# One core, attention and routed experts: the second stage turned into 32 equal steps, softmax sums from key tiles added on GpSimd

**Profiler page.** One profiled execution on the slowest core, in us unless ns is written; L12 is line 12 of the kernel. 1 busy time (PEld: TensorE's weight loads), 2 busy tenths in 40 slices (PEclk: granted clock), 3 DMA queues, 4 the chain that ended last, 5 costly groups with the idle time before them and its releaser, 6 DMA issues.

```text
span 1508.6 us, 25778 instructions
## 1 busy us (share of the span) xinstructions
PE 1382.6 (92%) x9192; PEld 863.6 (57%) x9192; DVE 859.8 (57%) x2626; ACT 372.8 (25%) x745; POOL 418.7 (28%) x712
## 2 busy tenths in 40 slices
PE   5999989878999999999999999999999999999996
PEld 4777777664446644754474457545654574466444
DVE  6777677753464565556464656455645474637461
ACT  2222121101332124123312321242133303230321
POOL 0455454441331124023302320242023202221321
PEclk9999999979999999999999999999999999999997
DMA  6232323163764265526553546363637264661532
GB/s 209 97 112 84 112 84 126 43 205 125 223 221 116 84 224 192 177 66 217 161 183 98 192 144 183 98 210 127 185 126 235 75 184 144 227 172 46 192 92 32
DMA packets 140090, 219.66 MB, mean 146 GB/s; under 512 B 18640, under 2 KB 85968, under 8 KB 139936
## 3 DMA queue, kind: packets, MB, share of 16 engines
q1 hardware_dynamic: 123824, 192.28, 36.6%
q0 software_dynamic: 16144, 25.74, 9.4%
HBM read 184.30 MB, written 33.98 MB: 145 GB/s over the span
## 4 chain that ended last, share of the span: by engine, by line
PE 53%; issue 14%; DVE 7%; ACT 4%; DMA 1%; DVEq 0%; POOL 0%; ACTq 0%; SPq 0%
PE ring L56 15%; PE ring L1164 6%; PE ring L1105 6%; PE ea L1059 6%; PE eb L1149 6%; PE eb L1059 5%; DVE peak L985 3%; PE ring L1111 2%; ACT prob L896 2%; PE ring L1090 1%; ACT shift_t L921 1%; PE sum_bank L1129 1%; DVE ring L985 1%; PE o_bank L1129 1%; PE ring L1173 1%
## 5 line engine op out<-in xcount | busy, mean ns | idle before, releaser
L794 POOL TENSOR_TENSOR pool_idle<-pool_zero 128x1 f32<-128x1 f32 x264 | 70.7, 268 | 876.9 <-PE ea L1048 344.8
L985 DVE CUSTOM_DVE_ANT_0 ring<-ring,mask 128x384 f32<-128x384 f32 (+3 forms) x512 | 233.5, 522 | 73.9 <-issue 73.8
L896 ACT ACTIVATE prob<-ring 128x512 f32<-128x512 f32 (+1 forms) x384 | 170.9, 532 | 127.9 <-PE ring L1111 127.9
L1090 PE MATMUL ring<-qk 32*128 32x128 f32 (+3 forms) x1024 | 153.2, 469 | 15.1 <-ACT prob L896 13.0
L949 DVE SCALAR_TENSOR_TENSOR he<-he,ea 128x384 f32<-128x384 f32 x32 | 17.7, 554 | 241.6 <-ACT he L879 241.6
L76 POOL DMA_INDIRECT slots<-entry,row_u x128 | 134.6, 1052 | 37.3 <-issue 37.2
L992 DVE RECIPROCAL by_cos<-sum_bank 128x512 f32<-128x512 f32 x32 | 107.2, 3350 | 48.9 <-PE sum_bank L1129 48.9
L1090 PEld LDWEIGHTS ring<-qk 32*128 32x128 f32 x1024 | 80.6, 184 | 67.9 <-issue 34.1
L1105 PE MATMUL ring<-qk 32*128 32x512 f32 (+3 forms) x1024 | 104.9, 471 | 12.0 <-ACT shift_t L921 10.7
L1059 PE MATMUL ea<-wgu,xeT 128*64 128x384 f32 x512 | 107.7, 499 | 2.7 <-DMA wgu<-in_w_up 2.0
L1059 PE MATMUL eb<-wgu,xeT 128*64 128x384 f32 x512 | 104.5, 486 | 0.0
(11 more groups left out here) (163 smaller groups left out, 2523.0 us busy)
## 6 DMA issues: line engine op xcount, KB each, us to landing
wgu<-in_w_gate SPq DMA_DIRECT2D x64, 768.0 KB, 8.1
wgu<-in_w_up SPq DMA_DIRECT2D x64, 768.0 KB, 9.8
wdn<-in_w_down SPq DMA_DIRECT2D x64, 768.0 KB
x_in<-in_x SPq DMA_DIRECT2D x8, 1024.0 KB, 6.0
xn_rows<-xn SPq DMA_DIRECT2D x8, 1024.0 KB, 4.3
out_rows<-y_out SPq DMA_DIRECT2D x32, 256.0 KB, 2.0
x_rows<-xn_rows SPq DMA_DIRECT2D x8, 1024.0 KB, 8.7
out_rows<-prob POOLq DMA_DIRECT2D x8, 1024.0 KB, 12.7
```

The source lines that it names most:

```text
L896: nc.scalar.activation(prob[:, h, KOFF[first]:KOFF[first] + width], bank_of("t", g, u, h)[:, 0:width], ACT.Exp, scale=SCALE)\
L985: last = nc.vector.tensor_tensor_reduce(out=part, in0=part, in1=mask[:, S - width:S], scale=1.0, scalar=-3e38, op0=ALU.add, op1=ALU.max, a ...
L1090: last = nc.tensor.matmul(b[:, col:col + width], qk[rows, 0, g, t * P:(t + 1) * P], qk[rows, 1, g, 0:width], start=(n == 0), stop=True, sk ...
```

**Timings so far.**

| | before |
|---|---|
| median of 3 runs | 1514.5 us (1513.14 to 1516.81) |
| the profiled execution: time, span | 1510.58 us, 1508.6 us |
| TensorE matmul (PE) busy | 1382.6 us, 92% of the span |
| TensorE weight load (PEld) busy | 863.6 us, 57% |
| VectorE (DVE) busy | 859.8 us, 57% |
| ScalarE (ACT) busy | 372.8 us, 25% |
| GpSimd (POOL) busy | 418.7 us, 28% |
| mean granted TensorE clock | 0.972 of full speed |

**Reference program.**

```python
xn = _layernorm(x, axis=-1)
# attention: B, S = 8, 512; NH, HD = 16, 32
q, k, v = (proj(Wq), proj(Wk), proj(Wv))
q = q * cos + rotate_half(q) * sin
k = k * cos + rotate_half(k) * sin
scores = jnp.einsum('bhqd,bhkd->bhqk', q, k) / math.sqrt(HD)
scores = jnp.where(causal, -jnp.inf, scores)
attn = jax.nn.softmax(scores, axis=-1)
out = jnp.einsum('bhqk,bhkd->bhqd', attn, v)
return jnp.einsum('bsh,oh->bso', out, Wo)
...
# routed experts: E, C, H, I = 64, 64, 512, 384
g = jax.nn.silu(jnp.einsum('ech,ehi->eci', x_ec, w_gate))
u = jnp.einsum('ech,ehi->eci', x_ec, w_up)
y = jnp.einsum('eci,eih->ech', g * u, w_down)
contrib = (y * w_ec[..., None]).reshape(-1, h)
combined = jnp.zeros_like(xf).at[tok_ec.reshape(-1)].add(contrib)
...
x = x + attention(xn) + experts(xn)
```

**Modification.** The second stage becomes 8 x 4 = 32 steps, one for each group of heads. A step projects the queries and keys of the next group (before, all eight projections stood at the head of a sequence), and carries the values and the normalisation of the group before it, across the border of a sequence too. The value projections fall into the first step of a sequence, the output projection of the sequence before into the second, the turning of the next sequence's rows into the third. The bank of the sums goes to the ring, which has five banks now; the experts' down product and the sums pass through the ring. GpSimd adds the key tiles of the exponentials into `acc`, and the sums are four matmuls over `acc` in place of 32 over `prob`. The output rows leave in four additions of one tile instead of one of four tiles, from a buffer of their own, and the loads of the gate and up weights are split into halves. What is shown is the core: the banks, the order of the ring, the new GpSimd additions and the second half of ScalarE's step, then VectorE's and TensorE's step. The projections, scores, rotation and experts' matmuls keep their shapes.

```diff
-        ring = [bank(f"ring{j}") for j in range(4)]
-        o_bank, sum_bank = bank("o_bank"), bank("sum_bank")
+        RING = 5
+        ring = [bank(f"ring{j}") for j in range(RING)]
+        o_bank = bank("o_bank")
...
-        by_cos = sb("by_cos", [P, 2, S])
-        by_sin = sb("by_sin", [P, 2, S])
+        by_cos = sb("by_cos", [P, S])
+        by_sin = sb("by_sin", [P, S])
+        o_f = sb("o_f", [P, S])
+        acc = sb("acc", [P, GH, S])
-        wo_out = prob[:, :, 0:H]
+        wo_out = sb("wo_out", [P, 2, H])
...
         for g in range(NG):
+            uses += s_use(g, 0) + qk_use(g, 0) + wo_use(g, 0)
+            uses += s_use(g, 1) + v_use(g, 0) + wo_use(g, 1)
+            uses += s_use(g, 2) + qk_use(g, 1) + v_use(g, 1) + wo_use(g, 2)
+            uses += [(("shift", g), 0, shift_in, NG, g + 1)]
+            uses += t_use(g, 0) + v_use(g, 2) + wo_use(g, 3)
+            uses += [(("sum", g), 0 if g else -1, o_inv, NG, g if g else NG)]
+            uses += t_use(g, 1) + v_use(g, 3)
+            uses += [(("x", k), 1, xo_lo, KC, k + 1) for k in range(KC)] if g == 2 else []
+            uses += t_use(g, 2)
+            uses += [(("dn", g), 0, ye_ready, NG, g + 1)]
...
+            def key_sums(i, g, u):
+                n = NG * i + g
+                if u == 0:
+                    pool.wait_ge(sum_done, START + n)
+                    pool.wait_ge(masked, START + NT * n + 1)
+                    take_wait()
+                    nc.gpsimd.tensor_copy(acc[:, :, 0:P], prob[:, :, KOFF[0]:KOFF[0] + P]).then_inc(acc_done, 1)
+                elif u == 1:
+                    pool.wait_ge(masked, START + NT * n + 3)
+                    nc.gpsimd.tensor_tensor(acc[:, :, P:S], prob[:, :, KOFF[0] + P:KOFF[0] + S],
+                                            prob[:, :, KOFF[1]:KOFF[1] + S - P], ALU.add).then_inc(acc_done, 1)
+                    pool.wait_ge(acc_done, START + NT * n + 2)
+                    nc.gpsimd.tensor_tensor(acc[:, :, 3 * P:S], acc[:, :, 3 * P:S],
+                                            prob[:, :, KOFF[3]:KOFF[3] + P], ALU.add).then_inc(acc_done, 1)
+                else:
+                    pool.wait_ge(masked, START + NT * n + 4)
+                    pool.wait_ge(acc_done, START + NT * n + 3)
+                    nc.gpsimd.tensor_tensor(acc[:, :, 2 * P:S], acc[:, :, 2 * P:S],
+                                            prob[:, :, KOFF[2]:KOFF[2] + 2 * P], ALU.add).then_inc(acc_done, 1)
...
+                for u in range(UN):
+                    causal(i, g, u)
+                    key_sums(i, g, u)
+                    if outputs and u == 0:
+                        add_output(i, g, NT - 1)
...
+                act.wait_ge(shift_full, START + n + 1)
+                nc.scalar.activation(shift_t[:], bank_of("shift", g)[:], ACT.Copy).then_inc(shift_in, 1)
+                if has_after(i, g):
+                    expert_rows(i, g + 1)
+                exps(i, g, 0)
+                if g == 0:
+                    value(i, 2)
+                if outputs:
+                    output(i, 3)
+                exps(i, g, 1)
+                if has_before(i, g):
+                    heads_out(i, g)
+                if g == 0:
+                    value(i, 3)
+                if has_after(i, g):
+                    expert_tanh(i, g + 1)
+                if g == 2 and not is_last(i):
+                    x_high(i + 1)
+                exps(i, g, 2)
...
+                peaks(i, g, 0)
+                if has_after(i, g):
+                    rope_products(i, g, 0)
+                peaks(i, g, 1)
+                if has_after(i, g):
+                    rope_sum(i, g, 0)
+                peaks(i, g, 2)
+                shifts(i, g)
+                if has_after(i, g):
+                    rope_products(i, g, 1)
+                    rope_sum(i, g, 1)
+                if not has_before(i, g):
                     dve.wait_ge(table_in, 32)
                     nc.vector.tensor_copy(row_g[:], table[:, :, 0])
                     nc.vector.tensor_copy(row_s[:], table_s[:, :, 0]).then_inc(table_ready, 1)
...
+                    expert_gate(0, 0)
                 else:
...
+                    heads_inverse(i, g)
+                    heads_out(i, g)
+                if g == 2 and not is_last(i):
+                    x_low(i + 1)
+                if has_after(i, g):
+                    expert_gate(i, g + 1)
+                expert_out(i, g)
...
+            def values(i, g):
+                n = NG * i + g
+                pe.wait_ge(masked, START + NT * n)
+                pe.wait_ge(o_ready, START + n - 1)
+                if g == 1:
+                    pe.wait_ge(v_ready, START + NT * (i + 1))
+                for t in range(NT):
+                    for h in range(GH):
+                        head = GH * ((g - 1) % NG) + h
+                        last = nc.tensor.matmul(o_bank[h * HD:(h + 1) * HD, t * P:S], v[:, t, head * HD:(head + 1) * HD],
+                                                prob[:, h, KOFF[t]:KOFF[t] + S - t * P],
+                                                start=(t == 0), stop=(t == NT - 1), skip_group_check=True)
+                last.then_inc(pv_done, 1)
+            def sums(i, g):
+                pe.wait_ge(acc_done, START + NT * (NG * i + g))
+                b = acquire(i, "sum", g)
+                for h in range(GH):
+                    last = nc.tensor.matmul(b[h * HD:(h + 1) * HD, :], ones[:], acc[:, h], start=True, stop=True,
+                                            skip_group_check=True)
+                last.then_inc(sum_done, 1)
+            def step(i, g):
+                before, after = has_before(i, g), has_after(i, g)
+                outputs = g == 1 and not is_first(i)
+                scores(i, g, 0)
+                if after:
+                    project_turned(i, g, 0)
+                if outputs:
+                    output(i, 0)
+                scores(i, g, 1)
+                if before:
+                    values(i, g)
+                if g == 0:
+                    project_values(i, 0)
+                if outputs:
+                    output(i, 1)
+                if before:
+                    expert_turn(i, g)
+                scores(i, g, 2)
+                if after:
+                    project_turned(i, g, 1)
+                if g == 0:
+                    project_values(i, 1)
+                if outputs:
+                    output(i, 2)
+                if not before:
+                    expert_rows(0, 0)
+                    expert_gate_up(0, 0, 0)
+                    expert_gate_up(0, 0, 1)
+                    expert_turn(0, 0)
+                shifts(i, g)
+                if after:
+                    expert_rows(i, g + 1)
+                scores_t(i, g, 0)
+                if after:
+                    expert_gate_up(i, g + 1, 0)
+                if g == 0:
+                    project_values(i, 2)
+                if outputs:
+                    output(i, 3)
+                if before:
+                    sums(i, g)
+                scores_t(i, g, 1)
+                if after:
+                    expert_gate_up(i, g + 1, 1)
+                if g == 0:
+                    project_values(i, 3)
+                if g == 2 and not is_last(i):
+                    turn_x(i)
+                scores_t(i, g, 2)
+                expert_down(i, g)
+            pe.wait_ge(begun, 1)
+            turn_x(-1)
+            for j in range(2):
+                project_turned(-1, NG - 1, j)
+            pe.wait_ge(const_set, 1)
+            all_steps(step, pe)
+            values(B, 0)
+            for t in range(NT):
+                output(B, t, range(NG - 1))
+            sums(B, 0)
+            for t in range(NT):
+                output(B, t, [NG - 1])
```

More of the change, by code:

```diff
@@ L652, in stage_two @@
[L652 to L657, removed]
@@ L661, in stage_two @@
+        wo_added = [sem(f"wo_added{u}") for u in range(2)]
+        gu_in = [count(f"gu_in{j}") for j in range(2)]
+        gu_done = [count(f"gu_done{j}") for j in range(2)]
+        dn_in = count("dn_in")
         xe_in, xeT_full, xeT_ready = sem("xe_in"), count("xeT_full"), count("xeT_ready")
-        gu_full, tanh_ready, gated, he_ready = count("gu_full2"), count("tanh_ready2"), count("gated"), count("he_ready")
+        tanh_ready, gated, he_ready = count("tanh_ready2"), count("gated"), count("he_ready")
@@ L709, in released, with v_use, wo_use @@
-        def released(i, *name):
[L711 to L718, removed]
+        HALVES = (range(0, KC // 2), range(KC // 2, KC))
+        uses = []
+        def v_use(g, t):
+            return [(("v", t), 0, v_ready, NT, t + 1)] if g == 0 else []
+        def wo_use(g, t):
+            return [(("wo", t), -1, wo_ready, NT, t + 1)] if g == 1 else []
@@ new lines, in stage_two, with is_tail, bank_of @@
+        while len(uses) % RING:
+            uses.append(None)
+        RING_N = len(uses)
```

(245 more changed lines are left out.)

476 lines of the change are left out of this document (165 added, 311 removed).

**After the run.** Faster: a run takes 3.8% less time than it did.

The changed kernel takes 1457.1 us (median of 4 runs, 1452.9 to 1462.5) against 1515.6 us: a ratio of 0.9618, 95% interval 0.9582 to 0.9654. It is faster by 58 us, and the time lies in the range that was given, 20 us above the predicted one. The profiled execution took 1458.5 us, its span is 1456.9 us, the mean granted TensorE clock 0.956.

A forecast was written before the change was run, and what follows sets the result against it. The prediction took TensorE to bound the second stage. Shorter sums (44 us) and fewer idle waits (44 us) made 88 us, less 10 given back for new waits and the tail, giving 1437 us, range 1410 to 1480.

The forecast's parts named there:

- TensorE bounds the second stage: Second stage: in a sequence of 142.0 us TensorE is busy for 134.7, VectorE for 78.4 and GpSimd for 33.9.
- The saving on the sums: Softmax sums on TensorE: 512 columns a head instead of 1280, 1.4 of 2.3 us saved a group, 44 us over 32.
- The waits between the scores go: TensorE's idle time in the second stage: 5.5 of 7.3 us a sequence gone, 44 us over 8 sequences.
- the last term: In-order queues and the longer last tail: new waits give back 10 us of the 88 us gain.
- GpSimd's price: GpSimd's additions and copy: 3584 elements a step, 6.0 us at the select's rate, within a step of some 33 us.
- the rival forecast: Slow GpSimd additions delay the last select, TensorE stalls 5 us a step: about 1590 us; chance of slower by over 0.3%: 0.07.

**Why the prediction was nearly right.**

**The main cause of the gain is the new order of the matmuls with its ring of five banks, not the shorter sums.** With the sums put back to 32 matmuls and no additions, the new order took 1462.5 us against 1513.2 before. The shorter sums with their additions add to that only 0.5% (ratios to the kernel before of 0.9618 and 0.9665, whose intervals overlap). With four banks in the ring, a bank of its own for the sums and GpSimd's long addition in three pieces, the same order took 1586.2 us; with five banks and the same three pieces it took 1429.6. How the gain divides between the order, the bank and the smaller parts of the change (split loads, output in four additions) is not shown, and neither is what a fifth bank would give the old order.

**TensorE bounds the second stage: right.** The saving on the sums came out too: with the additions left out, the one-pass sums in the new order took 1426.6 us, 36 less than the full sums, where 44 were forecast. (The full sums, where they were put, also fill a wait of 0.33 us in each step, 10.9 us in all, and that kernel waits 9 us longer at the borders between sequences.) What the prediction did not see is that the two gains hang together. In the old order, with the sums over one tile alone, the kernel took 1496.5 us, 17 less: the time on the sums had covered VectorE's reading of the peaks, and the next scores took 2.28 us instead of 1.15. Here a busy matmul could be counted as a saving only where no other wait lay hidden behind it.

**The waits between the scores go: right, and too small.** The prediction counted 5.5 us of TensorE's idle time a sequence as gone, 44 us in all. With the full sums kept, the new order took a sequence from 145.9 to 137.6 us, 66 us over eight. Of TensorE's waits, the one of the scores for the exponentials (13.0 us) went, and the one for the gated experts fell from 12.3 to 1.8 us. But the scores' matmuls also ran shorter: the first unit went from 1.86 to 1.14 us, the third from 1.72 to 0.71, with the same matmuls. Waits inside a group of matmuls had stood as busy time and were not in the count. A sequence went to 136.7 us with the whole change and to 133.5 without the additions, 99 us over eight for sums and waits together, where 88 were forecast.

**The step that failed is the last term, "I give back 10 for new waits in the in-order queues and at the longer last tail".** Two things took some 42 us. What the second stage takes beside eight steady sequences, while the pipeline fills and empties, grew from 33 us to 47 with the additions left out, by 14 us (and to 55 with them). And GpSimd's additions cost 28 us, though GpSimd is busy for only half of the span. The account closes: 99 - 14 - 28 = 57 us, against 58 measured. Once a sequence VectorE's subtraction of 512 elements from the high part of the outputs began 0.05 us after the addition of 1536 elements and took 3.93 us instead of 0.69. In VectorE's order the scaled expert rows come behind it; TensorE waited 2.15 us for their bank, and the eight matmuls after the wait ran at a clock of 0.53. That is 3.75 us, eight times, 30 us. The prediction gave no cost to an addition that holds up another engine. With the additions left out the kernel took 1426.6 us; with the long addition cut into three pieces, the same work, the subtraction took 1.78 us, TensorE did not wait, and the kernel took 1429.6 us.

In another step of the same trace the two begin in the other order:

```profile
706.71 0.69 DVE L1146 TENSOR_TENSOR oo_l<-o_f,oo_h 128x512 fp32r<-128x512 f32 x1 [0.70 <-ACT oo_h L997]
706.72 4.00 POOL L912 TENSOR_TENSOR acc<-prob 128x1536 f32<-128x1536 f32 x1
```

Then the subtraction takes 0.69 us and the addition 4.00 instead of 3.44. In all eight steps in which the addition begins 0.05 us ahead, it runs first and the subtraction waits for its end; in the 22 steps in which the two begin within 0.012 us of each other, the subtraction runs first and the addition is the longer one, also where the addition's start is recorded 0.01 us earlier. Both inputs of the subtraction and those of the addition lie in SBUF. The Trainium skill states the rule for this on the page "SBUF — State Buffer", section "Who interferes with whom": a VectorE instruction with two SBUF inputs and a GpSimd instruction that reads SBUF hold a shared port in turn, each for its whole length. This trace agrees, with 3.93 us in one order and 0.69 in the other.

**GpSimd's price: too low, and the wrong kind of price.** The estimate by the select's rate was 6.0 us a step; additions and copy took 3.44 + 1.27 + 2.37 + 0.61 = 7.7 us undisturbed. This length mattered little: the causal select that the values wait for held TensorE up once, for 1.5 us, so the rival forecast (TensorE stalling 5 us in each step behind slow additions, 1590 us) did not come about. What mattered was whom an addition keeps out while it runs.

**What to carry to other kernels.**

A saving on the bounding engine counts only where its time was not covering another engine's read; before taking the busy time of a group of matmuls as work, look at how long the same group takes elsewhere. Work moved to an idle engine should be cut into pieces shorter than the slack of the engine that it can keep out: here three pieces for one took the kernel from 1457.1 to 1429.6 us, 3 us above the kernel without any additions. A reordering that reuses banks sooner can need a further bank: with four in the ring the same order was slower than the old one.

**What the runs showed of the hardware.**

A TensorE wait of 2.15 us was followed by matmuls at half clock (0.53 granted, starts 0.43 us apart instead of 0.23) for 3.2 us, so wait and half clock together cost 1.75 times the wait. All eight waits of this kind in the changed kernel were followed by at least six matmuls at that pace, six of them at once and two after two to four matmuls at the full one. Not every wait was: in the kernel before, seven waits of 1.12 to 1.20 us ahead of the value projections left the starts 0.23 us apart. By element a GpSimd addition costs about twice its select: 3.44 us for 1536 elements and 1.27 for 512, against 0.64 for the select of 512 in the same kernel. What stays open: the wait of TensorE at six borders between sequences (1.3 us in the mean with the change, 2.9 with the full sums), and the share of the fifth bank in the old order; neither was tried.
